# A four-layer graph network: one-hots on ScalarE, and VectorE's operands in PSUM, in the edge MLP, the filter layer, the scatter and the last stage

### Which function is being tuned?

```python
# edge MLP
h = relu(concat(x[src], x[dst], edge_attr) @ W1.T + b1)
agg = segment_sum(h @ W2.T + b2, dst)
# filter
W = (softplus(edge_attr @ mlp_w0.T + mlp_b0) - log(2)) @ mlp_w2.T + mlp_b2
agg = segment_sum(c[:, None] * (W * h1[src]), dst)
# gated unit
a_in, a_out = seg_mean(feat_in[src], dst), seg_mean(feat_out[dst], src)
h = gru_cell(concat(a_in, a_out), h)
```

### What does the change do?

In layer 1 and in the scatter stage the turned one-hot is made on ScalarE, as relu(1 - |p - x|), in two activations instead of one comparison on VectorE; in the last stage so are both one-hots, with four activations of 128 columns and one of 512 each. In both edge stages the remaining one-hots on VectorE read the row of column numbers from PSUM (`columns`); in layer 1 the ranking keeps `match` in PSUM; in layer 2 the positive part of the softplus stays in its PSUM bank (`pt`), where VectorE reads it, so that the tile `pos` is gone, and the matmul that next writes the bank waits for VectorE's softening (`second`) instead of ScalarE's softplus (`copied`).

```diff
@@ stage_edges
-            src_bucket, slot_of, match, rank = (arena(c, RANKS0 + n * CHUNK, [CHUNK]) for n in range(1, 5))
+            src_bucket, slot_of, rank = (arena(c, RANKS0 + n * CHUNK, [CHUNK]) for n in range(1, 4))
+            match = pb("match", [P, 1024])[:, 0:CHUNK]
+            columns = pb("columns", [P, 512])[:, 0:P]
...
+            columns = pslot[:, 1, 512 - P:512]
...
-            pos = sb("pos", [P, 2, U, P])
...
-                act.activation(pos[:, q, :, :], x, ACT.Relu, bias=c.w["mlp_b0"][:, 0:1]).then_inc(copied, 1)
                 at_least(act, copied, 4 * k + 1, tick)
+                act.activation(x, x, ACT.Relu, bias=c.w["mlp_b0"][:, 0:1]).then_inc(copied, 1)
...
+            def one_hot_turned(k, i, r):
+                to = hot_t[:, r, :, :].rearrange("p u f -> p (u f)")
+                at_least(act, rows_in[r], 16 * (i + 1), tick)
+                at_least(act, ready, k - R + 1, tick)
+                act.activation(to, rows[:, r, :], ACT.Abs, bias=c.part[:, 0:1], scale=-1.0).then_inc(hots_t, 1)
+                at_least(act, hots_t, 2 * k + 1, tick)
+                act.activation(to, to, ACT.Relu, bias=c.ones[:, 0:1], scale=-1.0).then_inc(hots_t, 1)
...
-            staggered(act, BATCHES, R, {1: [(2, relu)], 2: [(1, softplus)]}[layer])
+            staggered(act, BATCHES, R, {1: [(0, one_hot_turned), (2, relu)], 2: [(1, softplus)]}[layer])
...
             def turn(k, i, r):
                 at_least(pe, attributes[r], 16 * U * (i + 1), tick)
-                at_least(pe, copied, 4 * (k - 1), tick)
+                at_least(pe, second, k - 1, tick)
...
+            dve.tensor_copy(columns, c.j[:, 0:P]).then_inc(start, 1)
...
-                    ins = dve.tensor_tensor(rank, rank, match, ALU.mult)
+                    ins = dve.tensor_tensor(match, rank, match, ALU.mult)
...
-                    ins = dve.tensor_tensor(slot_of, slot_of, rank, ALU.add)
+                    ins = dve.tensor_tensor(slot_of, slot_of, match, ALU.add)
...
-                        dve.tensor_scalar(hot[:, r, u, :], c.j[:, 0:P], local[:, bass.ds(k * U + u, 1)], c.cutoff[:, bass.ds(k * U + u, 1)],
+                        dve.tensor_scalar(hot[:, r, u, :], columns, local[:, bass.ds(k * U + u, 1)], c.cutoff[:, bass.ds(k * U + u, 1)],
...
-                    dve.tensor_tensor(hot[:, r, :, :], over(c.j[:, 0:P], U), wide(local[:, bass.ds(k * U, U)], P), ALU.is_equal).then_inc(hots, 1)
+                    dve.tensor_tensor(hot[:, r, :, :], over(columns, U), wide(local[:, bass.ds(k * U, U)], P), ALU.is_equal).then_inc(hots, 1)
...
-            def one_hot_turned(k, i, r):
-                at_least(dve, rows_in[r], 16 * (i + 1), tick)
-                at_least(dve, ready, k - R + 1, tick)
-                dve.tensor_scalar(hot_t[:, r, :, :].rearrange("p u f -> p (u f)"), rows[:, r, :], c.part[:, 0:1], None, ALU.is_equal).then_inc(hots_t, 1)
...
-                dve.scalar_tensor_tensor(out=soft[:, q, :, :].rearrange("p u f -> p (u f)"), in0=pos[:, q, :, :].rearrange("p u f -> p (u f)"),
+                dve.scalar_tensor_tensor(out=soft[:, q, :, :].rearrange("p u f -> p (u f)"), in0=pt[:, q, :, :].rearrange("p u f -> p (u f)"),
@@ stage_rows_by_src: the same one_hot_turned leaves VectorE for ScalarE, where it is made one batch ahead
             def step(k, i, r):
+                if k == 0:
+                    one_hot_turned(0, 0, 0)
+                if k + 1 < BATCHES:
+                    one_hot_turned(k + 1, (k + 1) // R, (k + 1) % R)
@@ stage_both_ways
+            def one_hot(way, k, i, r):
+                at_least(act, summed[way], k - R + 1, tick)
+                if way:
+                    at_least(act, arrived[1][r], 16 * (i + 1), tick)
+                for u in range(U):
+                    inside = ring[1][:, r, u, F + 1:F + 2] if way else c.local_d[:, k * U + u:k * U + u + 1]
+                    act.activation(hot[way][:, r, u, :], c.j[:, 0:P], ACT.Abs, bias=inside, scale=-1.0).then_inc(hots[way], 1)
+                to = hot[way][:, r, :, :].rearrange("p u f -> p (u f)")
+                at_least(act, hots[way], 5 * k + 4, tick)
+                act.activation(to, to, ACT.Relu, bias=c.ones[:, 0:1], scale=-1.0).then_inc(hots[way], 1)
...
-                    dve.tensor_tensor(hot[way][:, r, :, :], over(c.j[:, 0:P], U), wide(inside, P), ALU.is_equal).then_inc(hots[way], 1)
```

More of the change, by code:

```diff
@@ L1169, in step @@
                 if layer == 1:
-                    at_least(sp, hots_t, k - R + 1, tick)
+                    at_least(sp, hots_t, 2 * (k - R + 1), tick)
                     load_local_rows(sp, c, rows, k, r, rows_in)
@@ L1176, in step @@
                     if is_first(k):
-                        sp.wait_ge(start, 3)
+                        sp.wait_ge(start, 4)
                     sp.dma_start(c.by_src[bass.ds(k, 1), :, :, :].rearrange("one p u f -> p (one u) f"), filler[:, :, :]).then_inc(filled, 16)
@@ L1223, in hidden @@
                     which = loaded_values(nc, buckets, k, PE_ENGINE, NT - 1)
-                    at_least(pe, hots_t, k + 1, tick)
+                    at_least(pe, hots_t, 2 * (k + 1), tick)
                     at_least(pe, attributes[r], 16 * U * (i + 1), tick)
@@ L1250, in _ @@
             if layer == 2:
+                pe.wait_ge(start, 2)
                 for k in range(JC):
@@ L1260, in _ @@
             dve.wait_ge(start, 1)
+            dve.tensor_copy(columns, c.j[:, 0:P]).then_inc(start, 1)
             if layer == 1:
+                dve.wait_ge(start, 2)
                 dve.memset(filler[:, :, :], 0.0).then_inc(start, 1)
-                dve.wait_ge(start, 2)
+                dve.wait_ge(start, 3)
                 dve.memset(filler[:, :, F + 1:REV], float(NOWHERE)).then_inc(start, 1)
@@ L1327, in tile_hot @@
                             at_least(dve, summed, k - R + 1, tick)
-                        dve.tensor_scalar(hot[:, r, u, :], c.j[:, 0:P], local[:, bass.ds(k * U + u, 1)], c.cutoff[:, bass.ds(k * U + u, 1)],
+                            if k == 0:
+                                dve.wait_ge(start, 2)
+                                dve.wait_ge(spotted, 1)
+                        dve.tensor_scalar(hot[:, r, u, :], columns, local[:, bass.ds(k * U + u, 1)], c.cutoff[:, bass.ds(k * U + u, 1)],
                                           ALU.is_equal, ALU.mult).then_inc(hots, 1)
@@ L1365, in step @@
                 steps = []
-                if layer == 1 and new:
-                    steps.append(lambda: one_hot_turned(k, i, r))
                 if layer == 2 and there(2):
@@ L1587, in _ @@
             dve.memset(out[:, :, :, F:F + 1], 1.0).then_inc(start, 1)
[L1589 to L1593, removed]
         @block.tensor
@@ L1663, in step @@
                 for way in (1, 0):
-                    at_least(pe, hots[way], k + 1, tick)
+                    at_least(pe, hots[way], 5 * (k + 1), tick)
                     if way == 0:
@@ L1675, in _, with step @@
             rounds(pe, BATCHES, R, step)
+        @block.scalar
+        def _(act):
+            def one_hot(way, k, i, r):
[8 more added lines that the diff above has]
+                act.activation(to, to, ACT.Relu, bias=c.ones[:, 0:1], scale=-1.0).then_inc(hots[way], 1)
+            def step(k, i, r):
+                one_hot(1, k, i, r)
+                one_hot(0, k, i, r)
+            rounds(act, BATCHES, R, step)
         @block.vector
@@ L1683, in step @@
             def step(k, i, r):
[L1685 to L1689, removed]
-                    dve.tensor_tensor(hot[way][:, r, :, :], over(c.j[:, 0:P], U), wide(inside, P), ALU.is_equal).then_inc(hots[way], 1)
                 known = k if isinstance(k, int) else R
-                if known < BATCHES:
-                    one_hot(1)
-                    one_hot(0)
                 if known >= 2:
```

### Where does the old version spend its time?

The page is one execution under the profiler, slowest core; times in us unless marked ns, Lnnn a source line. Parts: engine busy times, 40 slices in busy tenths (PEclk is TensorE's granted clock), DMA queues, the critical chain, the costliest instruction groups (busy, mean ns, idle before and its releaser), DMA issues. The chain is left out here.

```text
span 7823.7 us, 93642 instructions
## 1 busy us (share of the span) xinstructions
PE 4083.4 (52%) x21856; PEld 3238.3 (41%) x21856; DVE 3798.7 (49%) x10354; ACT 2097.6 (27%) x4721; POOL 4680.1 (60%) x5009
## 2 busy tenths in 40 slices
PE   4355555552566666636777777323333334444447
PEld 3244444442444444424455555322222234444434
DVE  7555655566555555465555555400000045555555
ACT  2466666662211110024444444311111100000003
POOL 1455555542566666646666666366666666666651
PEclk7566676665777777767777777655555567777768
DMA  3233333340444444422222223122222223333340
GB/s 87 82 100 99 104 101 97 98 83 22 110 119 119 119 117 118 117 34 65 61 60 61 60 61 57 45 69 71 66 69 68 66 74 93 92 92 91 90 68 17
DMA packets 469119, 630.19 MB, mean 81 GB/s; under 512 B 117872, under 2 KB 324329, under 8 KB 468597
## 3 DMA queue, kind: packets, MB, share of 16 engines
q0 software_dynamic: 155776, 345.75, 17.6%
q1 hardware_dynamic: 312822, 278.45, 13.4%
HBM read 485.92 MB, written 141.12 MB: 80 GB/s over the span
## 5 line engine op out<-in xcount | busy, mean ns | idle before, releaser
L692 POOL DMA_INDIRECT e_ring<-table,gather_i x1760 | 1851.7, 1052 | 885.7 <-issue 512.0
L692 POOL DMA_INDIRECT at_ring<-keys_values,gather_i x880 | 858.0, 975 | 690.3 <-ACT arena L902 356.8
L1628 POOL DMA_INDIRECT rows_by_src<-rs_out,key x880 | 870.6, 989 | 451.1 <-issue 264.3
L692 POOL DMA_INDIRECT bw_ring_f<-table,gather_i x880 | 852.5, 969 | 424.2 <-issue 245.8
L723 DVE TENSOR_TENSOR arena<-arena,e_pa 128x128 f32 x1760 | 495.4, 281 | 1242.2 <-DMA e_ring<-table,gather_i 487.8
L1247 PE MATMUL e_pa<-e_msg,e_hot 128*128 128x128 f32 x3520 | 707.9, 343 | 548.4 <-DVE e_msg L1353 277.7
L1603 PE MATMUL rs_ph<-nodes,rs_hot_t 128*128 x1760 | 394.5, 405 | 897.7 <-ACT rs_out L1613 432.0
L1247 PEld LDWEIGHTS e_pa<-e_msg,e_hot 128*128 128x128 f32 x3520 | 603.1, 247 | 612.6 <-issue 316.8
L1603 PEld LDWEIGHTS rs_ph<-nodes,rs_hot_t 128*128 128x128 f32 x1760 | 352.2, 302 | 939.9 <-issue 939.5
L1671 PE MATMUL bw_par<-bw_ring_r,bw_hot_r 128*128 128x129 f32 x1760 | 353.8, 365 | 709.2 <-DVE arena L723 533.5
L1592 DVE TENSOR_SCALAR rs_hot_t<-rs_rows,part 128x512 f32<-128x512 bf16 x220 | 110.5, 509 | 1134.5 <-DMA table<-l2in_ring 890.5
(11 more groups left out here) (412 smaller groups left out, 9093.2 us busy)
## 6 DMA issues: line engine op xcount, KB each, us to landing
rows_by_src<-e_filler SPq DMA_DIRECT2D x220, 260.0 KB
bw_ring_r<-rows_by_src SPq DMA_DIRECT2D x220, 260.0 KB
at_rows<-local_rows SPq DMA_DIRECT2D x220, 128.0 KB
e_ring<-table,gather_i POOLq DMA_INDIRECT x1760
e_rows<-local_rows SPq DMA_DIRECT2D x220, 128.0 KB
rs_rows<-local_rows SPq DMA_DIRECT2D x220, 128.0 KB
e_attr<-edge_attr SPq DMA_DIRECT2D x880, 25.0 KB
at_ring<-keys_values,gather_i POOLq DMA_INDIRECT x880
```

What stands on the lines that cost most here:

```text
L692: pool.indirect_dma_start(ring[:, r, u, :], None, table, bass.IndirectOffsetOnAxis(index, 0)).then_inc(arrived[r], 16)
L1628: pool.indirect_dma_start(table, bass.IndirectOffsetOnAxis(place, 0), out[:, r, u, :], None, bounds_check=SLOTS - 1, oob_is_err=False).the ...
```

### How long did it take before?

| what | value |
|---|---|
| median of 3 runs | 7868.7 us |
| profiled execution, its own time | 7825.42 us |
| profiled execution, span | 7823.7 us |
| PE, PEld busy | 4083.4, 3238.3 us |
| DVE busy | 3798.7 us (49%) |
| ACT busy | 2097.6 us (27%) |
| POOL busy | 4680.1 us (60%) |
| e_ring gathers of both edge stages, first and last start | 2004.1 to 4886.0 us |
| rs_ph matmuls (scatter stage), first and last start | 5030.0 to 6269.7 us |
| bw_par matmuls (last stage), first and last start | 6317.4 to 7582.6 us |

### What was predicted before the run?

The prediction took GpSimd's indirect transfers to bound the changed stages. Gains of 160 us and at best 18 us, less returning waits, were counted as 145 us in all; likeliest 7725 us, range 7630 to 7865 us.

### What happened to the run time?

Change in run time: +2.3%.

The kernel takes 8027.1 us (median of 10 executions, 8017.8 to 8040.2) against 7851.5 us before (10 executions run with it, 7820.2 to 7881.4). The ratio is 1.0226, with a 95% interval of 1.0204 to 1.0249: slower, where faster was forecast. The profiled execution spans 8005.4 us against 7823.7 us. So 181.7 us are to be found.

What follows compares the result with a forecast made beforehand.

Steps and rivals of the forecast that it cites:

- Transfers fall from 1.05 to about 0.96 us, 160 us: Edge MLP and filter: with at most one SBUF tensor per VectorE operation, 1760 gathers lose 0.09 us each, 160 us.
- The stages run at the pace of GpSimd, and what VectorE does matters mainly by how it stretches the transfers: Changed stages: GpSimd's four transfers per 512-edge batch set the pace; waits for VectorE's message are only some 107 in 900 us.
- 33 of the 178 us that the gathers should give return as waits: Edge and last stages: some gain returns as waits for data, the ring holding only four batches; 145 us remain.
- ScalarE takes over the one-hots.: Last stage: two one-hots on ScalarE cost 3.97 us a batch, below the 5 us or so that four transfers need.
- The scatter stage should not move: Scatter stage: no change in time, because VectorE is almost idle there.
- 18 us in the last stage: Last stage: 880 gathers get 0.02 us shorter each, 18 us at best.
- The strongest other side: Filter's first matmul waits for softening, ScalarE's one-hots delay last-stage bursts: 264 us lost, about 7990 us; chance of slower 0.12.

### Why was the prediction wrong?

The forecast was 7725 us (7630 to 7865); the kernel took 8027 us against 7851 us before, 1.0226 times as long. The main cause: with gathers that follow each other without a gap but the 0.30 us of issue, TensorE's results in the two edge stages reach the waiting engines only when GpSimd's run of gathers has ended (of VectorE's adds held for over 1 us, 108 of 110 in the filter and 64 of 71 in the edge MLP, against 60 of 157 and 55 of 106 before), and in the edge MLP the change had also put VectorE's next message behind one more of these waits. In the edge MLP the two work together and their shares overlap: of its 148 us, the old order alone returned 111 and pauses between the gathers alone 134. The filter's 36 us go with the gapless gathers: pauses returned 32 to 43.

- "Transfers fall from 1.05 to about 0.96 us, 160 us." This mechanism and its size were right: a gather that starts while VectorE softens takes 0.94 us where it took 1.46, the mean of the edge stages is 946 ns, and GpSimd is busy 186 us less (1852 to 1666 us). The Trainium skill, page "SBUF — State Buffer", section "Who interferes with whom", has a VectorE instruction with two SBUF inputs contend with a GpSimd instruction that reads SBUF, as a gather does for its row numbers (`gather_i`); the gathers' fall to 946 ns with at most one such input agrees.
- "The stages run at the pace of GpSimd, and what VectorE does matters mainly by how it stretches the transfers." This is the step that failed. 106.8 us of waits for the message in 900 us were taken as the small remainder of a stage bound by GpSimd. They were the stop of a cycle: run until the ring is full, stop until VectorE frees a slot. Faster gathers fill the ring sooner, and the stop grew. The forecast let 33 of the 178 us that the gathers should give return as waits. In fact GpSimd's idle time in front of the edge stages' gathers rose by 368 us (885.7 to 1254.0), twice what the gathers gave. The counter-test is plain: with 294 us of pauses added to GpSimd, one after each gather, the edge MLP fell from 1500 to 1366 us, the filter from 1377 to 1345 us and the kernel from 1.0226 to 1.0023 of the time before (8027 to 7838 us). With the edge MLP's gathers stretched again to 1141 ns by SBUF operands, that stage fell to 1377 us. More work on the supposed bottleneck made the kernel faster.
- "ScalarE takes over the one-hots." The price was right (the last stage's activations take 387 and 386 ns, and that stage kept its length, 1270 to 1274 us). What was overlooked is what the move leaves behind. VectorE's queue alternates steps and adds, and the one-hot had been the first step. Without it the message moved ahead of the first add, and the next message behind that add, a one-hot, three adds and a ranking step. When the add is held, the slot that GpSimd wants is held some 2.6 us longer. An empty first step in VectorE's queue, with the one-hot still on ScalarE, brought the edge MLP from 1500 to 1389 us and the kernel to 1.0100 [1.0070, 1.0130] of the time before. Putting the one-hot back on VectorE as the first step gave 1386 us. As its last step, with the message still ahead of the first add, it gave 1460 us, 40 us less than on ScalarE; how those 40 us come about wasn't measured.
- Rivals that fell: the one-hot coming too late from ScalarE (made a batch earlier: 1511 us), and the edge MLP's 260 KB store for each batch (moved to the filter: 1472 us there, and the filter, with the store in it, 1374 us).
- "The scatter stage should not move": it moved by -7 us. "18 us in the last stage": its gathers fell from 969 to 946 ns, 20 us in all, and the stage gained nothing (+4 us), for GpSimd's waits took it up (424 to 448 us of idle time).
- The strongest other side named the filter's first matmul, which now waits for the softening, and ScalarE's bursts in the last stage, and gave 7990 us. The time was near, the reason was not: TensorE waited 94 us for the softening, but with a pause after every second gather the filter took 1334 us, less than before the change, though the matmul still had to wait for the softening; and the last stage lost nothing.

What stays open is why TensorE's results come late in a run of gathers. The runs show when it happens and what ends it, not which part of the chip does it. The edge MLP's 1389 us with the old order, and the filter's 1377, are 37 and 36 us above before; that these are the same effect is supported by the pauses, which took 32 to 43 us from the filter. TensorE's granted clock also fell, from 0.74 to 0.70 in the edge MLP and from 0.72 to 0.69 in the filter. In the edge MLP that isn't the cause of what is left: with the old order the clock there was 0.76, above before, and the stage still took 1389 us. In the filter no run separates the clock from the gathers.

### What carries over to other kernels?

An engine that is busy two thirds of a stage and stops regularly for a slot of a ring is part of a cycle; find out what frees the slot, and what that waits for, before its instructions are made shorter. When a step leaves an in-order queue, write the queue down anew: what moved ahead of a wait, and what now stands behind it, can cost more than the step did. A cheap test for whether an engine bounds a stage is to give it a little more to do: here a memset of 0.17 us and a wait for it after each gather made the changed kernel 2% faster.

### What did the runs show of the hardware?

TensorE and the queue that issues transfers get slow in long runs of indirect gathers on GpSimd. In the run shown of the edge MLP, from 9 us into it, small matmuls of which twelve otherwise take 0.83 us come 0.7 to 2.1 us apart. The queue on SyncE, after the change, shows the same, first inside a run and then after it:

```profile
2869.30 7.08 SPq L1176 DMA_DIRECT2D e_attr<-edge_attr  x4
...
2877.58 1.80 SPq L1176 DMA_DIRECT2D e_attr<-edge_attr  x4
```

Four loads are issued in 7.08 us against 1.80 us. In the traces, SyncE's moves and sums between registers, which take 0.03 us in the median, take some 0.70 us when they are slow (over 0.5 us): 322 of 1744 in the edge MLP and 234 of 1726 in the filter, against 115 of 1741 and 172 of 1733 before the change. So this too is older than the change, and short pauses don't end it: with one after every second gather it is 343 of 1736 in the edge MLP.

After the change, engines that wait for TensorE mostly go on 1 to 2.5 us after the last gather has ended, two of them within 0.1 us of each other though they wait for different matmuls (4517.52 and 4517.59 in the filter). The ends of matmuls are modelled in the profile, so it can be the matmul's end or its signal that is late. VectorE reads its bucket numbers into registers just before the held add, but ScalarE, which reads none, is held as long; so that reading can't be the whole of it. In the last stage, whose gathers are as short (946 ns) and partly wait for a transfer instead (196 us), no time was lost.

The Trainium skill, page "SBUF — State Buffer", section "Who interferes with whom", says that PE and ACT never wait on anyone for SBUF's ports. No run here shows a port behind these waits, and none shows that one isn't; SyncE's slow instructions on registers, which name no tensor, are something that a port of SBUF alone would not explain.
